# Attention heads in two row halves of TensorE, with scores and transposed scores alternating

## The diff under test

- Heads are spread over two halves of the partitions, rows 0 to 63 and 64 to 127: `qst` and `kst` hold 8 slots in place of 16, units with an even number in the lower half and those with an odd number in the upper. A score takes 48 rows of one half (it was 68 rows from 0), a transposed score 50 (it was 98).
- In each unit of a step, TensorE's program alternates one score of unit g with the transposed scores of one head of unit g ^ 1, which lie in the other half. The mask's product goes ahead of them.
- The product that added the latent mask in bf16 is gone: the mask lies in 64 more rows of `rqT` and `lat_k`, in one fp32 product over 128 rows.
- The transpose of the maxima goes from unit 2 to unit 3, that of `mixed` from unit 3 to unit 4. The maxima go to `qst` in two transfers.
- Each side's six transfers of a block load go by runs of parts and half; the load of blocks 4 and 5 stands ahead of the attention stage's steps.
- Rows that were cleared with zeros are no longer multiplied; one memset by GpSimd fills `kst` with ones. The columns of the q and k weights are put in another order by two copies of ScalarE.

```diff
@@ load_parts
-    tile, order = ((held.qst, PARTS_Q), (held.kst, PARTS_K))[side]
-    for row, part in enumerate(order):
-        sp.dma_start(tile[row * HD:(row + 1) * HD, :, dst],
-                     scratch[side][part, :, src].rearrange("(h d) t -> d h t", d=HD)).then_inc(s_load[r // LC], 16)
+    tile = (held.qst, held.kst)[side]
+    rows = scratch[side].rearrange("a (d h) t -> (a d) h t", h=H)
+    for x in range(2):
+        for first, parts in RUNS:
+            to = x * HALF_ROWS + first * HD
+            part = 0 if side == 0 else 3 - parts
+            sp.dma_start(tile[to:to + parts * HD, :, dst],
+                         rows[part * HD:(part + parts) * HD, x * SLOTS:(x + 1) * SLOTS, src])\
+              .then_inc(s_load[r // LC], 16)
@@ first stage, VectorE and GpSimd
-            clear(nc.vector, *CLEARED[0])
+            nc.vector.memset(held.rqT[LD:2 * LD], 0.0)
+            nc.vector.memset(lat_k[LD:2 * LD], 0.0)
+            nc.gpsimd.memset(held.kst[:].bitcast(F32), PAIR_OF_ONES).then_inc(s_ones, 1)
-            clear(nc.gpsimd, *CLEARED[1])
@@ first stage, ScalarE
+            for side in range(2):
+                nc.scalar.activation(wqk[:, side].rearrange("k (d h) -> k d h", h=H),
+                                     wqkv[:, side * D:(side + 1) * D].rearrange("k (h d) -> k d h", h=H),
+                                     ACT.Copy).then_inc(s_lanes, 1)
@@ attend, SyncE
             load(step(0, LC))
+            load(step(0, 2 * LC))
...
-                    sp.dma_start(qst[MROW:MROW + 2, :, ring(n)], mT[:, n.mod(2), :])\
-                      .then_inc(s_mrow[n.mod(2)], 16)
-                if s.k == -1:
-                    load(step(0, 2 * LC))
+                    for x in range(2):
+                        sp.dma_start(qst[x * HALF_ROWS + MROW:x * HALF_ROWS + KALL, :, ring(n)],
+                                     mT[x * H:(x + 1) * H, n.mod(2), :]).then_inc(s_mrow[n.mod(2)], 16)
@@ attend, TensorE
+            def score(n, g, a):
+                if a == 0:
+                    pe.wait_ge(s_max.sem, s_max.after(n, g + 1 - 2))
+                bank, slot = psS[g % 2], g // 2 * 2 + a
+                rows = slice(g % 2 * HALF_ROWS, g % 2 * HALF_ROWS + MROW)
+                q = qst[rows, slot, ring(n)]
+                if n.mod(RING):
+                    last = nc.tensor.matmul(bank[:, a], q, kst[rows, slot, ring(n - 1, 2)], start=True, stop=True)
...
+            def mask_t(n, g):
+                sides = sides_of(n)
                 pe.wait_ge(s_exp.sem, s_exp.after(n, g + 1 - 2))
...
+            def score_t(n, g, a):
+                if a == 0 and not masked(n, g):
+                    pe.wait_ge(s_exp.sem, s_exp.after(n, g + 1 - 2))
+                unit = g ^ 1
+                bank, slot = psST[g % 2], unit // 2 * 2 + a
+                rows = slice(unit % 2 * HALF_ROWS, unit % 2 * HALF_ROWS + KALL)
+                for side in sides_of(n):
+                    last = nc.tensor.matmul(bank[:, a, side * P:(side + 1) * P],
+                                            kst[rows, slot, ring(n - 1 + side)], qst[rows, slot, ring(n)],
...
             def emit(s):
                 for g in range(UN):
-                        scores(n, g)
-                        scores_t(s, g)
+                    if s.live and masked(s, g):
+                        mask_t(s, g)
+                    if s.live and g == 0:
+                        pe.wait_ge(s_mrow[s.mod(2)], s.over(2, 2 * 16, 2 * 16))
+                    for a in range(2):
+                        if (s + 2).live:
+                            score(s + 2, g, a)
+                        if s.live:
+                            score_t(s, g, a)
...
-                    if g == 2 and (s + 1).live:
+                    if g == 3 and (s + 1).live:
                         n = s + 1
                         pe.wait_ge(s_neg.sem, s_neg.after(n))
                         pe.wait_ge(s_lpTc.sem, s_lpTc.after(s - 1))
-                        nc.tensor.transpose(psM, mparts[:, n.mod(2)].rearrange("p a h -> p (a h)"),
+                        nc.tensor.transpose(psM, mparts[:, n.mod(2)].rearrange("p x a h -> p (x a h)"),
                                             identb[:]).then_inc(s_mT.sem, 1)
...
-                        nc.tensor.matmul(psLS, rqT[:, ring(s)], lat_k[:, s.k // BB, :],
-                                         start=True, stop=False)
-                        first = PC * (RING - 1 - s.mod(RING))
-                        window = lat_col[:, s.over(RING), first:first + NLAT]
-                        nc.tensor.matmul(psLS, lat_row[:],
-                                         window.unsqueeze(1).broadcast_to([PC, LH, NLAT]),
-                                         start=False, stop=True).then_inc(s_lsc.sem, 1)
+                        nc.tensor.matmul(psLS, rqT[:, s.mod(BB) * P:(s.mod(BB) + 1) * P], lat_k[:, s.k // BB, :],
+                                         start=True, stop=True).then_inc(s_lsc.sem, 1)
```

More of the change, by code:

```diff
@@ L43 @@
 LATW = PC * (RING - 1) + NLAT
+SLOTS = H // 2
+HALF_ROWS = P // 2
 LC = 2
@@ L46 @@
 LOADS = 13
[L47 to L50, removed]
+RUNS = ((0, 3), (3, 2), (5, 1))
+MROW = 6 * HD
 KALL = MROW + 2
@@ L56 @@
 SELECTED = (0, 2, 3, 4, 6)
+PAIR_OF_ONES = 1.0 + 2.0 ** -9 - 2.0 ** -16
 EPS = 1e-5
@@ L154, in of_attend @@
         self.b1f = early[0:3 * E, E * I + E * P:E * I + E * P + I]
-        self.qst = sb("qst", [P, H, RING * P], BF16)
-        self.kst = sb("kst", [P, H, RING * P], BF16)
+        self.qst = sb("qst", [P, SLOTS, RING * P], BF16)
+        self.kst = sb("kst", [P, SLOTS, RING * P], BF16)
         self.vst = sb("vst", [P, NB, H, VW])
-        self.rqT = sb("rqT", [LD, RING * P])
-        self.ones = sb("ones", [2 * H, RING * P], BF16)
+        self.rqT = sb("rqT", [P, BB * P])
     def of_ffn(self, sb):
@@ L234, in load_rest @@
     r = n.mod(RING)
-    src, dst = bass.ds(n.times(P), LC * P), slice(r * P, (r + LC) * P)
-    sp.dma_start(held.rqT[:, dst], rq_t[:, src]).then_inc(s_load[r // LC], 16)
+    src = bass.ds(n.times(P), LC * P)
+    place = n.mod(BB) * P
+    sp.dma_start(held.rqT[0:LD, place:place + LC * P], rq_t[:, src]).then_inc(s_load[r // LC], 16)
 def sandwich(nc, x, qkv_w, qkv_b, rq_w, rq_b, rkv_w, rkv_b, rout_w, rout_b, out_w, out_b, gl_w, gr_w,
@@ L261, in sandwich @@
         X = sb("X", [P, NB, D])
-        lat_k = sb("lat_k", [LD, B, LH * NLAT])
+        lat_k = sb("lat_k", [P, B, LH * NLAT])
         lat_v = sb("lat_v", [P, B, 2, D])
@@ L270, in sandwich @@
         for_attend = [
-            (held.maskk_f[:], c_maskk[:, 0]), (held.lat_row_f[:], c_latrow), (held.lat_col_f[:], c_latcol),
+            (held.maskk_f[:], c_maskk[:, 0]),
+            (lat_k[P - NLAT:P].rearrange("j b (h l) -> j (b h) l", h=LH),
+             c_maskq[0:NLAT, 0, P:P + NLAT].unsqueeze(1).broadcast_to([NLAT, B * LH, NLAT])),
             (held.maskq[:], c_maskq[:, 0:2]),
@@ L319, in project @@
         wrout = sb("wrout", [LD, D])
+        wqk = sb("wqk", [D, 2, P])
         bq = sb("bq", [P, 1])
@@ L448, in first_blocks @@
                 if k == 0:
-                    sp.wait_ge(s_clear, 2 * len(CLEARED))
+                    sp.wait_ge(s_ones, 1)
                     sp.wait_ge(s_out[0], STORES * 2)
@@ L498, in evacuate @@
                     nc.vector.scalar_tensor_tensor(out=resid[:, u, side], in0=bank[:], scalar=bias[:, 0:1],
-                                                   in1=split[:, u, side, 0], op0=ALU.add,
+                                                   in1=split[:, u, side, 2 * side], op0=ALU.add,
                                                    op1=ALU.subtract).then_inc(s_res.sem, 1)
@@ L561, in low_parts @@
                     pool.wait_ge(s_mid.sem, s_mid.after(c, side + 1))
-                    nc.gpsimd.tensor_tensor(split[:, u, side, 2], resid[:, u, side], split[:, u, side, 1],
+                    nc.gpsimd.tensor_tensor(split[:, u, side, 2 - 2 * side], resid[:, u, side], split[:, u, side, 1],
                                             ALU.subtract).then_inc(s_lo.sem, 1)
-            clear(nc.gpsimd, *CLEARED[1])
             def emit(c):
@@ L571, in emit @@
                     low_parts(c)
[L572 to L578, removed]
             schedule(pool, emit)
@@ L601, in high_parts @@
                     act.wait_ge(ready.sem, ready.after(c))
-                    nc.scalar.activation(split[:, u, side, 0], bank[:], ACT.Identity,
+                    nc.scalar.activation(split[:, u, side, 2 * side], bank[:], ACT.Identity,
                                          bias=bias[:, 0:1]).then_inc(s_hi.sem, 1)
@@ L626, in _ @@
             act.wait_ge(s_later, 16 * len(later))
-            for dst, src in ((held.maskk[:].rearrange("p s q -> p (s q)"), held.maskk_f), (held.lat_row[:], held.lat_row_f),
-                             (held.lat_col[:], held.lat_col_f)):
-                nc.scalar.activation(dst, src[:], ACT.Copy).then_inc(s_prep, 1)
```

(95 more changed lines are left out.)

37 lines of the change are left out of this document (9 added, 28 removed).

## What the kernel has to compute

```python
# x: (2, 2048, 128); 16 heads of 8; block 128, window 128; 64 latents, 4 latent heads of 8
q, k, v = split(ln(x) @ qkv_w + qkv_b)
scores = einsum('bhnqd,bhnkd->bhnqk', qb, kb) * scale       # a block against itself and the one before
scores = where((dist > 0) & (dist <= w) & (k_gpos >= 0), scores, NEG)
local = einsum('bhnqk,bhnkd->bhnqd', softmax(scores), vb)
rk, rv = split(pooled @ rkv_w + rkv_b)                       # pooled: means of 32 tokens
lscores = where(arange(64) < chunk_ids, einsum('bhsd,bhld->bhsl', rq, rk) * lscale, NEG)
remote = (softmax(lscores) @ rv) @ rout_w + rout_b
gate = sigmoid(local @ gl_w + remote_h @ gr_w)
attn = (gate * local + (1 - gate) * remote_h) @ out_w + out_b
x = x + ln(attn)
# then x = x + ln(ffn(ln(x))): argmax router, 4 experts 128 -> 512 -> 128, exact gelu
```

## Where the time went without the edit

| | before |
|---|---|
| time, median of 3 runs | 612.51 us (611.91 to 615.68) |
| the profiled execution's own time | 614.46 us |
| span of its profile | 612.7 us |
| TensorE busy | 567.2 us (93%) |
| VectorE busy | 447.5 us (73%) |
| GpSimd busy | 350.8 us (57%) |
| ScalarE busy | 286.6 us (47%) |
| mean granted TensorE clock | 0.958 |

### Its profile

How to read it: one execution, slowest core, us unless ns; L and a number is a source line. 1 busy time by engine, 2 the same in 40 slices (tenths; PEclk the granted TensorE clock), 3 DMA queues, 4 the chain that set the end, 5 groups by cost and what they waited for, 6 DMA issues and landing times. The chain is left out here.

```text
span 612.7 us, 16884 instructions
## 1 busy us (share of the span) xinstructions
PE 567.2 (93%) x5398; PEld 387.4 (63%) x5403; DVE 447.5 (73%) x2027; ACT 286.6 (47%) x787; POOL 350.8 (57%) x765
## 2 busy tenths in 40 slices
PE   7897976999999999989999999978899999999992
PEld 3554433677777777657777777744467766776672
DVE  6786375588889888868887888875564667666646
ACT  1364303576767677647676767863221122112110
POOL 4466201478887888747887888897112332442351
PEclk9798997699999999979999999998999999999997
DMA  3366434325443355333433340000000000000001
GB/s 94 103 193 184 134 64 47 56 54 74 58 51 40 42 62 66 43 39 38 50 42 39 42 57 4 3 3 2 0 2 1 2 18 17 17 0 18 19 17 34
DMA packets 47774, 28.05 MB, mean 46 GB/s; under 512 B 5483, under 2 KB 46739, under 8 KB 47691
## 3 DMA queue, kind: packets, MB, share of 16 engines
q1 hardware_dynamic: 46634, 26.68, 25.9%
q10 hardware_dynamic: 1056, 0.35, 0.2%
HBM read 17.77 MB, written 8.91 MB: 44 GB/s over the span
## 5 line engine op out<-in xcount | busy, mean ns | idle before, releaser
L1021 DVE CUSTOM_DVE_ANT_0 added<-psS,maskq 128x256 bf16<-128x256 f32 x512 | 205.2, 412 | 56.3 <-PE psS L879 50.4
L1247 ACT ACTIVATE probs<-psST 128x512 f32<-128x512 f32 x240 | 144.6, 603 | 99.7 <-PE psST L900 98.5
L900 PE MATMUL psST<-qst,kst 98*128 98x128 bf16 x992 | 100.5, 223 | 5.6 <-DMA qst<-mT 5.6
L900 PEld LDWEIGHTS psST<-qst,kst 98*128 98x128 bf16 x992 | 77.7, 100 | 25.8 <-DMA qst<-mT 6.9
L879 PE MATMUL psS<-kst,qst 68*128 68x256 bf16 x448 | 89.1, 281 | 4.7 <-issue 2.6
L1162 POOL TENSOR_SCALAR_AFFINE_SELECT probs<-probs 128x256 f32<-128x256 f32 x150 | 62.0, 413 | 37.4 <-ACT probs L1247 37.4
L917 PE MATMUL psPV<-probs,vst 128*9 128x128 f32 x1984 | 80.7, 280 | 0.7 <-POOL probs L1165 0.4
L1684 ACT ACTIVATE hT<-fpsH 128x512 f32<-128x512 f32 x32 | 19.1, 598 | 121.6 <-PE fpsH L1428 121.6
L1165 POOL TENSOR_SCALAR_AFFINE_SELECT probs<-probs 128x256 f32<-128x256 f32 x150 | 61.4, 410 | 0.0
L879 PEld LDWEIGHTS psS<-kst,qst 68*128 68x128 bf16 x448 | 34.6, 102 | 38.9 <-issue 21.9
L1425 PE MATMUL fpsH<-xehi,w1hi 128*128 128x512 f32 x128 | 55.7, 435 | 0.0
(11 more groups left out here) (178 smaller groups left out, 1153.2 us busy)
## 6 DMA issues: line engine op xcount, KB each, us to landing
qst<-q_parts SPq DMA_DIRECT2D x96, 64.0 KB
kst<-k_parts SPq DMA_DIRECT2D x96, 64.0 KB
q_parts<-early SPq DMA_DIRECT2D x8, 384.0 KB, 2.6
k_parts<-early SPq DMA_DIRECT2D x8, 384.0 KB, 2.7
X<-in_L_attn_x_dram SPq DMA_DIRECT2D x8, 256.0 KB, 3.1
out_dram<-res SPq DMA_DIRECT2D x8, 256.0 KB, 2.2
early<-in_L_ffn_W_dram SPq DMA_DIRECT2D x4, 256.0 KB
rq_t<-early SPq DMA_DIRECT2D x8, 64.0 KB, 2.9
```

The source lines that it names most:

```text
L900: last = nc.tensor.matmul(bank[:, a, side * P:(side + 1) * P], kst[0:KALL, h, ring(n - 1 + side)], qst[0:KALL, h, ring(n)], start=not mask ...
L1021: taken = nc.vector.tensor_tensor_reduce(added[:, 2 * (g % 2) + a], psS[g % 2][:, a], mask, 1.0, NEG * 4, ALU.add, ALU.max, rowmax[:, n.mo ...
L1247: nc.scalar.activation(probs[:, g], psST[g % 2][:].rearrange("p a c -> p (a c)"), ACT.Exp, scale=SCALE).then_inc(s_exp.sem, 1)
```

## On the chip

New time over old: 0.9356, so faster.

| | before | after |
|---|---|---|
| time, median | 612.21 us (611.36 to 615.68, 4 runs) | 573.47 us (572.13 to 575.28, 4 runs) |
| ratio, 95% interval | | 0.9356 [0.9305, 0.9408] |
| span of the profile | 612.7 us | 571.6 us |
| VectorE busy | 447.5 us (73%) | 441.9 us (77%) |
| TensorE busy | 567.2 us (93%) | 532.0 us (93%) |

The kernel is 38.7 us faster.

The account below looks back on a forecast made before the run. TensorE was taken to bound the attention steps, with VectorE's 8.2 us next. Steps 19 us, lower-clock stretches 2, earlier load 3 and clearing 1 sum to 25 us: 612.5 - 25 = 587.5, predicted 588 us, between 571 and 606.

Parts of the forecast that it names:

- What set the pace: Attention steps: TensorE sets the 9.6 us pace; after the change it needs 7.6 to 8.2 us, VectorE 8.2.
- the overlap of the two row halves: Each unit's scores and transposed scores overlap, freeing 0.15 to 0.23 us in a unit, 1.2 to 1.8 us in a step.
- the latent product: Attention steps: one latent product less gives TensorE about 0.2 us more.
- 9.0 us for a step: An attention step falls from 9.6 to 9.0 us, not reaching VectorE's 8.2 us; 0.6 us x 31 = 19 us.
- The fears behind it: Attention steps: only double score banks, and scores queued behind waits for exponentials, keep the step above VectorE's 8.2 us.
- the start: Ahead of the steady attention steps: 3 us from an earlier block load and perhaps 1 us from clearing that leaves.
- the earlier load of blocks 4 and 5: At the start TensorE waits 4.9 us for the row of maxima queued behind this load; moving it earlier gives 3 us.
- the clearing that is gone: At the start: clearing that leaves VectorE and GpSimd may give 1 us.
- the stretches at a lower clock: Where the clock is at 0.69, TensorE's relief counts fully, about 2 us more.
- The 19: Attention steps: 0.6 us saved in each of 31 steps, 19 us.
- The strongest objection: Halves do not overlap, switches drain the array (0.05 us per unit), maxima 0.2 us late: 630 us; slower by over 1% 0.05.

## Looking back

### Why the prediction was right, and where its terms were off

The change made the kernel 38.7 us faster mainly because TensorE now forms the scores of one unit and the transposed scores of another at the same time, in two halves of its rows. A second, smaller part is memsets that left the first stage.

**What set the pace: right for TensorE, likely for VectorE.** Before the change TensorE was busy 99.4 us in 100 in the attention stage and VectorE 85.8. It was said that TensorE gives way and VectorE becomes the limit. After it VectorE is busy 94.85 us in 100 at a granted clock of 1.00, and a further small product for TensorE in each step left the time at 573.0 us (573.5 without it). That TensorE gave way is shown. That VectorE is what holds the step is read from its busy time alone; no run changed VectorE's work. Nor was TensorE without rest all through the stage before, as was said: from 260 to 270 us it was busy 7.37 us in 10.

**The main cause, the overlap of the two row halves: right, but the relief is smaller than one unit showed.** The expectation took one unit, in which two scores and four transposed scores took 0.55 us one behind the other, and put the relief at 0.15 to 0.23 us in each of eight units, 1.2 to 1.8 us in a step, and 0.2 us more for the latent product. They take 0.32 us now. But only some units took 0.55 us before: three of the eight, such as one followed by a product into `psC`, took 0.44 to 0.46 us, a relief of 0.12 to 0.13, and the three with a mask went from 0.76 to 0.64 us. Timeline of the kernel before, for a unit with a mask and for one followed by `psC`:

```profile
226.71 0.38 PE L879 MATMUL psS<-kst,qst 68*128 68x256 bf16 x2
...
227.47 0.62 PE L917 MATMUL psPV<-probs,vst 128*9 128x128 f32 x16
...
231.38 0.38 PE L879 MATMUL psS<-kst,qst 68*128 68x256 bf16 x2
231.60 0.39 PE L900 MATMUL psST<-qst,kst 98*128 98x128 bf16 x4
231.82 0.39 PE L988 MATMUL psC<-ident,pvs 128*128 128x128 f32 x2
```

and of the changed kernel, for a unit with a mask:

```profile
228.58 0.38 PE L888 MATMUL psST<-maskk,identb 128*128 128x512 bf16 x1
228.89 0.28 PE L869 MATMUL psS<-kst,qst 48*128 48x256 bf16 x1
...
229.22 0.62 PE L919 MATMUL psPV<-probs,vst 128*9 128x128 f32 x16
```

TensorE's work in a step fell from 0.9937 x 9.6 = 9.54 us to 0.9441 x 8.71 = 8.22 us, by 1.3 us with the latent product. The expected work was 7.6 to 8.2 us, so this is its upper edge. It leaves TensorE level with VectorE's 8.26 us and not below it. With the same number of rows, the same loads and the same order, but both kinds of scores in one row half, the six products took 0.55 us again, a step went from 8.71 to 9.88 us, and the kernel took 619.1 us, more than the 612.1 us of the kernel before. So the gain of the step, 9.6 - 8.71 = 0.9 us, hangs on the overlap, and is 25 of some 30 us over the stage. The Trainium skill, "TensorE: Matmul & The Clock Gate", section "Part 3: Packing small matmuls — row/col tiling", says that products in different row groups run at the same time; the trace agrees, a score and a transposed score both start at 227.93 us.

**The term mis-sized in the steps: 9.0 us for a step.** Two steps take 17.42 us, so one takes 8.71. VectorE's work in a step is 0.9485 x 8.71 = 8.26 us, as foreseen (8.2), but the loss on top of it was put at 0.8 us and is 0.45. The fears behind it, double banks and scores queued behind exponentials, cost little: VectorE's waits for scores (L869) come to 6.1 us in the 170 us from 200 to 370, about 0.3 us in a step.

**The term most off: the start.** 3 us were expected of the earlier load of blocks 4 and 5 and 1 us of the clearing that is gone. It was the other way round. With that load put back alone the kernel took 572.8 us, no change. With memsets of the old sizes put back alone it took 587.7 us, 14.2 us more. (The 4.9 us wait for a transfer that the earlier load was to shorten is gone in both kernels, with the load early or late; what ended it stays open.) The timeline of the kernel before shows how clearing does this, since it acts through another engine:

```profile
50.30 1.59 POOL L404 MEMSET kst<- 128x1792 f32 x1
...
52.13 1.01 POOL L556 TENSOR_TENSOR rstd<-var_eps,mhalf 128x4 f32<-128x4 f32 x1
...
53.17 4.21 DVE L489 TENSOR_SCALAR xn<-X,mv,rstd 128x128 f32<-128x128 f32 x4 [1.53 <-POOL rstd L556]
...
55.40 1.59 POOL L404 MEMSET qst<- 128x1792 f32 x1
...
57.45 1.12 PE L643 MATMUL psT<-ident,xn 128*128 128x128 f32 x4 [3.64 <-DVE xn L489]
...
59.92 2.05 PE L662 MATMUL psV<-wqkv,xnT 128*128 128x128 f32 x8
```

The first of these memsets stands ahead of GpSimd's `rstd`, and VectorE waits 1.53 us for that. The second follows GpSimd's other work without a gap, VectorE's norm beside both takes 4.21 us in place of 1.11, TensorE stands idle for 3.64 us, its granted clock falls (0.64 and 0.68 in the next two stretches of 5 us), and the products behind it take 2.05 us where they took 1.14. The changed kernel forms its first maximum 13.4 us earlier, at 68.12 us; with the memsets back it is formed at 79.64 us, so 11.5 of the 13.4 us are theirs. The Trainium skill, "SBUF — State Buffer", section "Who interferes with whom", says that VectorE in a mode with two ports, which `tensor_scalar` can enter, and GpSimd shut each other out for a whole instruction; 4.21 us against 1.11 agrees with that.

**Given back at the start: not foreseen.** From the first maximum to the transfer of block 0's maxima 83.02 - 68.12 = 14.9 us pass, where it was 89.13 - 81.48 = 7.65. TensorE's granted clock is 0.50 from 70 to 100 us there, and was 1.00 from 70 to 100 before. That takes back 7.3 of the 13.4 us, about 1.1 us of it by the transpose of the maxima, which stands one unit later now (an estimate: the units there start 82.40 - 81.32 = 1.08 us apart). That the halved clock takes the rest is read from the trace and was not tried alone. In the kernel before, the clock of 0.50 came only later, between 105 and 115 us; this stretch and the 4.9 us wait for a transfer fell away, so that the lead at block 3 is 11.0 us (111.92 us in place of 122.94).

**The sum.** 25 us were expected, 38.7 came, 573.47 us, inside the range of 571 to 606 us and near its lower end. By the spans of the two profiles it is 41.1 us: 11 at the start, where 4 were expected, and 30 in the steps, where 19 were expected and 2 more for the stretches at a lower clock. The 19 came out as 28 x 0.9 = 25 us behind block 3. The 2 came out as about 5 us: the stretch between 258 and 284 us, where TensorE stood idle for 2.6 us, its clock fell and two steps took 25.5 us in place of 19.2, did not come back at all, and the clock is 1.00 from 110 to 350 us. With both kinds of scores in one half the clock kept full there too, so this part does not hang on the overlap; its cause stays open.

**The strongest objection was half true.** It said that each switch between half the rows and all of them drains TensorE and that the halves do not overlap. The switch is real: when both kinds of scores stayed in one half, from a product over half of the rows to one over all rows 0.32 us passed in place of the 0.22 us of the kernel before, and 0.33 in place of 0.22 on the way back, twice the 0.05 us that the objection allowed for it. The Trainium skill, "TensorEngine Tiling (Array Packing)", section "Key Properties", says that a change of tiling mode drains TensorE, and these 0.1 us agree. In the changed kernel it shows too, 226.76 - 226.45 = 0.31 us from the mask's product to the first score. But the 0.32 and 0.64 us of a unit hold it already and are less than before, and the engine that pays it has slack.

### What to carry to other kernels

Two sets of small products that fill less than half of TensorE's rows are worth placing in the two halves when both are wanted at the same time and go to different banks; count a tenth of a microsecond for each switch to or from a product over all rows, and keep such switches few. Then ask which engine is next: here VectorE had 8.2 us of work in a step of 9.6, and of TensorE's relief of 1.3 us the step gained 0.9. Size such a relief over all units of a step: what one unit showed was nearly twice what the others gave. Work such as clearing that seems to fill idle time on GpSimd can stretch VectorE's operations beside it, and a few microseconds of wait that reach TensorE are paid again in its clock.

### What the runs showed of the hardware that was not expected

- TensorE starts a product of the other row half ahead of one that stands before it in the program. With both scores of a unit ahead of its transposed scores, the first transposed score started at 228.32 us, with the first score, and the second score at 228.44, and the six were over in 0.33 us; the kernel ran no slower for it, at 0.9299 [0.9245, 0.9354] of the time before against 0.9356. The Trainium skill, "TensorE: Matmul & The Clock Gate", section "The mechanism", says that matmuls start and end strictly in the order of the program; the starts in this trace differ from that, and the measurement decides.
- A switch between products over 48 or 50 rows and products over all rows costs 0.10 to 0.11 us (0.32 and 0.33 us from start to start). With 68 or 98 rows beside the mask's product it was 0.22 us and nothing was lost.
- In the changed kernel and in all variants of it TensorE's clock falls to half as the attention stage begins, at about 70 us (80 us with the memsets), and stays there for 30 us or more. Ahead of it the engine ran fillers and then waited 2.63 us for VectorE; the kernel before did the same at 81 us and kept its full clock until about 100 us. What makes the difference was not tried, and stays open; it costs the start most of the 7.3 us given back there.
